# A graph attention layer on eight cores: single-tile loads at the start, four stages of the running maximum, other PSUM banks, another order of the closing steps

## The chip, the cores and the metric

The kernel runs on one Trainium2 chip, on all 8 of its cores, each with its own share of the output rows and no traffic between them. The time is that of the slowest core in device microseconds; a profile shows one execution, on its slowest core (core 1 here) unless another is named.

## What is computed

```python
Wh = h @ W_w.T                      # h: 8192 x 128
si = Wh @ a1;  sj = Wh @ a2
e = si[:, None] + sj[None, :]
e = jnp.where(e >= 0, e, 0.2 * e)
e_masked = jnp.where(adj == 0, -1e9, e)      # adj: 8192 x 8192, int32
alpha = softmax(e_masked, axis=1)            # 0 where a row is all masked
agg = alpha @ Wh
elu = jnp.where(agg > 0, agg, jnp.expm1(agg))
return layer_norm(h + elu, gamma, beta)
```

All numbers are float32. `adj` has about 9 neighbours a row and is read in full: 33.6 MB for one core.

## The kernel before, in words

**Who does what.** A core owns 1024 rows of the output, 8 blocks of 128 (`OWN`). The 8192 neighbours are 64 tiles of 128 (`NT`), turned so that the core's own come first. For a tile, the host has laid out `adj_t`: 128 partitions (neighbours) by 1024 columns (own rows), 4 KB a partition. Two tiles lie side by side, so that a pair is 8 KB a partition, 1 MB in all. x comes in 16 groups of four tiles, 258 KB each.

**The arithmetic.** With the running maximum M of sj, the softmax weight is a product of a part of the row, a part of the neighbour, and a maximum: VectorE makes `wgt` = min(max(p, g), mask), where p (128 x 1024, the same on all partitions, in PSUM) is exp(-0.8 * max(si + M, 0)), and g and q are exponentials of sj - M, one number per neighbour (`weights`, line 600). The mask's bits come straight from the int32 tile. ScalarE scales the tile of x by q (`scale_tile`, L459). TensorE multiplies: for each of the 8 blocks `wgt` of the block is the weight load and the scaled x with q as a 129th column is what moves (`product`, L293); f32 takes two matmul instructions. Sums stay in four PSUM banks (`acc`), parts of 3, 2, 2 and 1 blocks (`PARTS`).

**Stages.** M must cover every tile that uses it. sj of a group of x is found by VectorE (`score`, L554). The tiles are split in `STAGES`: 0 to 15, 16 to 39, 40 to 63. Before a stage ends, its successor's maximum is taken over all groups up to the successor's end: `part_max` on VectorE, `column_max` on TensorE (L299, a spread over partitions into PSUM), `whole_max` and `gaps`, two halves of `rises` (L583), `leaky` and `drops` on VectorE, at the tiles given by `MAX_AT`; `factors`, `p_half` (L418), `join` and, at the change, `rescale` (L453: 8 instructions that shrink the 8 blocks of `acc`) on ScalarE. The first product of each part in a new stage waits for the rescale of the part. The tables p of odd and even stages lie in `p_one` and `p_two` in turn, 1024 columns or two banks each, which also lend space to the spread of si (`spread`), the maximum's matmul, the widened gamma and beta (`widen_rows`, L306) and the last transposes and projections.

**Loads.** All are issued by SP in the order of `loads_of` on one queue: the constants, x groups 0 to 3, then pairs of adjacency tiles with x groups between them as `X_AT` says (key: the tile after which the group is scored). There are 20 tile buffers; a pair waits until VectorE has used the tiles that were in its buffers (`e_ready`). The last 12 tiles (`ENDS`) are loaded in two pieces: first blocks 0 to 4 of all twelve (2.5 KB a partition, "b"), then blocks 5 to 7 of all ("c", 1.5 KB).

**The end.** TensorE does blocks 0 to 4 of tiles 52 to 57, then waits for all twelve b pieces, and finishes block 0, 1, 2 and so on, six products each (`end_block`). In between the finished parts are turned and projected (`turn` L347, `project` L359). Behind the tiles, for each of the four parts: ScalarE takes the sums (L466), copies the transposed ones (L473), makes the exponential and the positive part (L481, L487); VectorE inverts the denominators (L626, L629), adds (L635, L644), takes statistics (L652, L658, L663), centres (L669) and, when GpSimd has the inverse deviation (L744), scales (L679); SP stores the part. The order across parts is written out by hand on each engine: on VectorE `scale` of part k-1 stands between the two additions of part k, and `invert` of part k+1 behind them.

**The start.** TensorE runs `warm` matmuls on zeros while x arrives. ScalarE keeps both halves of si (L494), which it copies out of `p_one`, because the first p is written there.

Of the kernel before, what the change touches and what calls it, by code (L numbers as in the profile page):

```python
# [32 lines left out]
SPANS = [(0, 5), (5, OWN)]  # L33
AHEAD = 4

STAGES = [(0, 16), (16, 40), (40, NT)]

XB = 4
GROUPS = [(t, XB) for t in range(0, NT, XB)]
FIRST_GROUPS = STAGES[0][1] // XB  # L40
X_AT = {1: 4, 3: 5, 5: 6, 7: 7, 9: 8, 10: 9, 14: 10, 18: 11, 22: 12, 26: 13, 30: 14, 34: 15}
MAX_AT = {10: 1, 34: 2}


def loads_of():

    order = [f"x{n}" for n in range(FIRST_GROUPS)] + ["a0"]
    for t in range(2, NT - ENDS, 2):
        for before in (t - 1, t):
            if before in X_AT:  # L50
                order.append(f"x{X_AT[before]}")
        order.append(f"a{t}")
        if t == 4:
            order.append("tail")
    for c in range(len(SPANS)):
        order += [f"{'bc'[c]}{t}" for t in range(NT - ENDS, NT)]
    return order
# [15 lines left out]
def gat_kernel(nc, x_flat, adj_t, a_and_w, w_t_and_rows, out):  # L73

    ctx = ExitStack()
    with ctx:  # L76
# [47 lines left out]
        v_ps = p_two[:, 0:2 * D]  # L124
        wide_ps = p_two[:, 0:2 * D]
        wt_sb = wgb_sb[:, 0:D]
        gamma_sb, beta_sb = (wide_sb[:, n, :] for n in range(2))

        def max_ps_of(s):

            return (p_two, p_two, p_one)[s][:, 512:512 + P]

# [8 lines left out]
        rows_ready = sem("rows_ready")  # L141
        adj_loaded = [sem(f"adj_loaded{k}") for k in range(BUFS // 2)]
        early_loaded = [sem(f'early_loaded{k}') for k in range(ENDS)]
        late_loaded = [sem(f'late_loaded{k}') for k in range(ENDS)]
# [79 lines left out]
        def _(sp):  # L224
            def load_x(n):
# [3 lines left out]
                    x_loaded[n], 16)  # L229

            def load_adj(t):
                if t >= BUFS:
# [24 lines left out]
            for load in loads_of():  # L257
                if load == "tail":
                    load_tail()
                elif load[0] == "x":  # L260
                    load_x(int(load[1:]))
                elif load[0] in "bc":
                    load_end(int(load[1:]), "bc".index(load[0]))
                else:
                    load_adj(int(load[1:]))
# [6 lines left out]
        def _(pe):  # L272
# [105 lines left out]
            for t in range(NT - ENDS):  # L378
                if t - 1 in MAX_AT:
                    column_max(MAX_AT[t - 1])  # L380
                if t == 8:
                    widen_rows()
                tile(t)
# [21 lines left out]
            end_block(6)  # L405
            end_block(7, 0, 4)
            turn(2)
            end_block(7, 4, BY_BLOCK)
            turn(3)
# [3 lines left out]
        @block.scalar  # L413
        def _(act):
            def p_half(s, h):

                act.wait_ge(rise_ready, 2 * s + h + 1)
                nc.scalar.activation((p_one, p_two)[s % 2][:, halves(h)], rise[:, halves(h)], ACT.Exp,  # L418
                                     scale=SLOPE - 1.0).then_inc(p_ready, 1)
# [71 lines left out]
            nc.scalar.copy(work[:, 0:2, :].rearrange("p n k -> p (n k)"), v_ps).then_inc(v_ready, 1)  # L491
            for h in range(2):
                act.wait_ge(si_wide, h + 1)
                nc.scalar.copy(si_sb[:, halves(h)], p_one[:, halves(h)]).then_inc(si_kept, 1)  # L494

            p_half(0, 0)
# [3 lines left out]
            p_half(0, 1)  # L500
            join(0)
            for t in range(1, STAGES[0][1]):
                scale_tile(t)
            act.wait_ge(rows_wide, 1)
            nc.scalar.copy(wide_sb[:, :, :].rearrange("p n k -> p (n k)"), wide_ps).then_inc(rows_ready, 1)  # L505
            act.wait_ge(rows_ready, 1)
            for s in (1, 2):
                t0, t1 = STAGES[s]
# [17 lines left out]
            positive(1)  # L526
            take_sums(2)
            take_sums(3)
            take_turned(2)
            take_turned(3)  # L530
# [5 lines left out]
        def _(dve):  # L536
# [41 lines left out]
            def rises(s, h):  # L578
                dve.wait_ge(si_kept, h + 1)
                if s > 0:  # L580

                    dve.wait_ge(p_ready, 2 * (s - 1) + h + 1)
                nc.vector.tensor_scalar(rise[:, halves(h)], si_sb[:, halves(h)], top_of(s), 0.0,  # L583
                                        ALU.add, ALU.max).then_inc(rise_ready, 1)
# [13 lines left out]
            def weights(t, part):  # L598
                s = stage_of(t)
                return nc.vector.scalar_tensor_tensor(out=wgt[:, t % SLOTS, part], in0=(p_one, p_two)[s % 2][:, part],  # L600
                                                      scalar=g_cols[:, t:t + 1],
# [3 lines left out]
            def tile(t):  # L605
# [4 lines left out]
                if t == STAGES[s][0] > 0:  # L610
                    dve.wait_ge(g_ready, s + 1)
                    dve.wait_ge(p_ready, 2 * (s + 1))
                dve.wait_ge(adj_loaded[t % BUFS // 2], 16 * (t // BUFS + 1))
                weights(t, slice(0, ROWS)).then_inc(e_ready, 1)
# [78 lines left out]
            dve.wait_ge(g_ready, 1)  # L693
            dve.wait_ge(adj_loaded[0], 16)
            for h in range(2):
# [29 lines left out]
            for k in range(len(PARTS)):  # L725
                add_exponential(k)
                if k > 0:
                    scale(k - 1)
                add_positive(k)
                if k + 1 < len(PARTS):  # L730
                    invert(k + 1)
                statistics(k)
                moments(k)
                variance(k)
                centre(k)
            scale(len(PARTS) - 1)

# [62 lines left out]
```

## Time and profile before

| | us |
|---|---|
| median of 3 runs | 149.32 (148.55 to 149.49) |
| profiled execution, its time | 149.24 |
| profiled execution, its span (first to last instruction, slowest core) | 147.7 |
| spans of the 8 cores | 146.7 to 147.7 |
| TensorE matmul busy | 132.1 (89%) |
| TensorE weight load busy | 125.5 (85%) |
| VectorE busy | 112.7 (76%) |
| ScalarE busy | 38.9 (26%) |

Busy time is a sum over stretches that are limited by different things. The core moved 38.62 MB by DMA. The time of an execution is its span plus 1.5 us around it. In the rows, "L293" is a line of the kernel; `SP` windows list no busy engine, only clock, DMA share and rate.

### The profile page before, as it was taken

What the parts mean: (1) busy time and instruction counts of PE and PEld (TensorE: products, weight loads), DVE (VectorE), ACT (ScalarE), POOL (GpSimd) and SP (SyncE); (2) the same over time, 40 slices, a digit from 0 to 9 for tenths busy, and PEclk for the clock granted to TensorE, in tenths of its full rate; (3) what the DMA queues carried; (4) which work ended last, traced back from release to release, by engine and by line L of the source; (5) the groups of instructions that cost most, each with busy time, mean ns of one, the idle gap of its engine ahead of it and who ended that gap; (6) DMA issues with size and microseconds to landing.
All of it is one profiled execution on the core that took longest, in us unless ns stands there. A gap on an engine that the chain in (4) does not pass through costs nothing.

```text
span 147.7 us, 2909 instructions; the slowest of 8 cores (146.7 to 147.7 us)
## 1 busy us (share of the span) xinstructions
PE 132.1 (89%) x1106; PEld 125.5 (85%) x1106; DVE 112.7 (76%) x296; ACT 38.9 (26%) x127; POOL 4.1 (3%) x12
## 2 busy tenths in 40 slices
PE   4978999996998999999999999999999999989600
PEld 2645899996998999999999999999999999979400
DVE  0495998786989978786969899876986499292592
ACT  3116920010017990000000174960000001451510
POOL 3000000000000000000000000000000000020111
PEclk9999999999999999999999999999999999999955
DMA  4899999999999999999999999999999982002011
GB/s 105 210 295 324 316 322 302 320 338 308 349 338 330 328 345 326 334 320 349 321 334 351 320 357 322 340 338 212 344 278 279 268 298 97 0 0 58 0 36 53
DMA packets 10893, 38.62 MB, mean 262 GB/s; under 512 B 1152, under 2 KB 3968, under 8 KB 7552
## 3 DMA queue, kind: packets, MB, share of 16 engines
q1 hardware_dynamic: 10880, 38.44, 81.2%
q8 instruction: 9, 0.15, 0.4%
q14 instruction: 4, 0.03, 0.1%
HBM read 37.91 MB, written 0.52 MB: 260 GB/s over the span
## 4 chain that ended last, share of the span: by engine, by line
PE 61%; DMA 16%; SPq 11%; DVE 4%; issue 3%; ACT 2%; POOL 0%; POOLq 0%; DVEq 0%
PE acc L293 59%; DMA adj_sb<-adj_t 16%; SPq L235 7%; SPq L228 4%; ACT work L481 1%; PE p_two L359 1%; DVE wgt L600 1%; DVE junk L554 1%; DVE work L679 1%; ACT agg L487 1%; POOL rstd L744 0%; PE p_one L359 0%; PE p_two L347 0%; POOLq L76 0%; SPq L247 0%
## 5 line engine op out<-in xcount | busy, mean ns | idle before, releaser
L293 PE MATMUL acc<-x_sb,wgt 128*128 128x129 f32 x896 | 102.7, 276 | 1.8 <-DVE wgt L600 1.7
L293 PEld LDWEIGHTS acc<-x_sb,wgt 128*128 128x128 f32 x896 | 101.1, 192 | 3.0 <-DVE wgt L600 2.6
L600 DVE SCALAR_TENSOR_TENSOR wgt<-p_one,g_cols,adj_sb 128x1024 f32<-128x1024 f32 (+3 forms) x53 | 51.5, 1017 | 11.3 <-DMA adj_sb<-adj_t 10.5
L600 DVE SCALAR_TENSOR_TENSOR wgt<-p_two,g_cols,adj_sb 128x1024 f32<-128x1024 f32 x24 | 30.0, 1278 | 6.1 <-DMA adj_sb<-adj_t 6.0
L459 ACT ACTIVATE x_sb<-x_sb,q_cols 128x128 f32<-128x128 f32 x56 | 16.9, 415 | 0.1
L293 PE MATMUL acc<-own_scaled,wgt 128*128 128x129 f32 x128 | 15.6, 279 | 1.0 <-DVE wgt L600 1.0
L293 PEld LDWEIGHTS acc<-own_scaled,wgt 128*128 128x128 f32 x128 | 14.7, 192 | 2.1 <-DVE wgt L600 1.1
L554 DVE CUSTOM_DVE_ANT_0 junk<-x_sb,work 128x128 f32<-128x128 f32 x64 | 14.5, 285 | 0.0
L425 ACT ACTIVATE g_cols<-gap 128x24 f32<-128x24 f32 (+1 forms) x3 | 0.7, 218 | 36.8 <-DVE gap L575 36.8
L466 ACT COPY sums<-acc 128x258 f32<-128x258 f32 (+2 forms) x4 | 1.5, 375 | 33.0 <-PE acc L293 33.0
L281 PE MATMUL acc<-zeros 128*128 128x387 bf16 x24 | 6.6, 419 | 1.9 <-POOL zeros L752 1.9
L744 POOL TENSOR_TENSOR rstd<-var_eps,minus_half 128x2 f32<-128x2 f32 (+2 forms) x4 | 3.0, 739 | 140.3 <-DVE var_eps L663 140.3
L542 DVE CUSTOM_DVE_ANT_0 junk<-x_sb,work 128x128 f32<-128x128 f32 x8 | 1.8, 286 | 5.7 <-ACT work L491 5.7
L281 PEld LDWEIGHTS acc<-zeros 128*128 128x128 bf16 x24 | 2.8, 119 | 3.7 <-POOL zeros L752 1.9
L554 DVE DVE_READ_ACCUMULATOR2_ANT s_cols<- 128x1 f32 x64 | 5.2, 82 | 0.0
L453 ACT ACTIVATE acc<-acc,shrink 128x129 f32<-128x129 f32 x16 | 4.3, 357 | 2.6 <-PE acc L293 2.6
L635 DVE SCALAR_TENSOR_TENSOR work<-work,x_sb 128x256 f32<-128x256 f32 (+2 forms) x4 | 1.7, 421 | 4.1 <-ACT work L481 4.1
L583 DVE TENSOR_SCALAR agg<-si_sb,top 128x512 f32<-128x512 f32 x6 | 2.9, 481 | 1.0 <-ACT si_sb L494 1.0
L505 ACT COPY wide_sb<-p_two 128x256 f32<-128x256 f32 x1 | 0.4, 372 | 11.5 <-PE p_two L306 11.5
L288 PEld LDWEIGHTS p_one<-ident,si_cols 128*128 128x128 f32 x16 | 2.3, 220 | 1.3 <-DVE si_cols L542 1.3
L418 ACT ACTIVATE p_one<-agg 128x512 f32<-128x512 f32 x4 | 2.4, 599 | 2.2 <-DVE agg L583 2.2
L679 DVE SCALAR_TENSOR_TENSOR work<-work,rstd,wide_sb 128x128 f32<-128x128 f32 x8 | 2.4, 346 | 0.6 <-POOL rstd L744 0.4
(57 smaller groups left out, 46.4 us busy)
## 6 DMA issues: line engine op xcount, KB each, us to landing
adj_sb<-adj_t SPq DMA_DIRECT2D x26, 1024.0 KB, 26.3
x_sb<-x_flat SPq DMA_DIRECT2D x16, 258.0 KB, 19.6
adj_sb<-adj_t SPq DMA_DIRECT2D x12, 320.0 KB, 22.7
adj_sb<-adj_t SPq DMA_DIRECT2D x12, 192.0 KB, 11.9
out<-work SPq DMA_DIRECT2D x2, 128.0 KB, 1.8
out<-work SPq DMA_DIRECT2D x1, 192.0 KB, 3.3
aw_sb<-a_and_w SPq DMA_DIRECT2D x1, 65.0 KB, 1.9
wgb_sb<-w_t_and_rows SPq DMA_DIRECT2D x1, 65.0 KB, 14.4
```

The costliest lines, as they stand in the source:

```text
L228: sp.dma_start(x_sb[:, first:first + count, :].rearrange("p b k -> p (b k)"), rows).then_inc(x_loaded[n], 16)
L235: sp.dma_start(adj_sb[:, t % BUFS:t % BUFS + 2, :].rearrange("p a r -> p (a r)"), adj_t[t // 2, :, :, :].rearrange("p a r -> p (a r)")).th ...
L281: nc.tensor.matmul(acc[:, n % BANKS, 0:3 * DB], zeros[:, 0:P], zeros[:, :], start=True, stop=True, skip_group_check=True)
L293: return nc.tensor.matmul(acc_of(b), wgt[:, t % SLOTS, b * P:(b + 1) * P], table_of(t), start=False, stop=t == NT - 1, skip_group_check=True)
L418: nc.scalar.activation((p_one, p_two)[s % 2][:, halves(h)], rise[:, halves(h)], ACT.Exp, scale=SLOPE - 1.0).then_inc(p_ready, 1)
L453: nc.scalar.activation(acc_of(b), acc_of(b), ACT.Copy, scale=shrink[:, s, b:b + 1]).then_inc(rescaled, 1)
L459: nc.scalar.activation(table_of(t)[:, 0:D], x_sb[:, t, 0:D], ACT.Copy, scale=q_cols[:, t:t + 1]).then_inc(scaled, 1)
L554: ins = nc.vector.tensor_tensor_reduce(junk[:, n % 2, k, :], x_sb[:, t, 0:D], v2_row, 1.0, 0.0, ALU.mult, ALU.add, s_cols[:, t:t + 1])
L583: nc.vector.tensor_scalar(rise[:, halves(h)], si_sb[:, halves(h)], top_of(s), 0.0, ALU.add, ALU.max).then_inc(rise_ready, 1)
L600: return nc.vector.scalar_tensor_tensor(out=wgt[:, t % SLOTS, part], in0=(p_one, p_two)[s % 2][:, part], scalar=g_cols[:, t:t + 1], in1=ad ...
L679: nc.vector.scalar_tensor_tensor(out=work[:, b, :], in0=work[:, b, :], scalar=rstd[:, b:b + 1], in1=beta_sb[:, :], op0=ALU.mult, op1=ALU.a ...
L744: nc.gpsimd.tensor_tensor(rstd[:, b0:b1], var_eps[:, b0:b1], minus_half[:, b0:b1], ALU.pow).then_inc(rstd_ready, 1)
```

## The change

The first 16 adjacency tiles are loaded one by one (rows of 4 KB), each with a semaphore of its own. There are four stages, 0 to 15, 16 to 31, 32 to 47, 48 to 63; `X_AT` and `MAX_AT` follow, so that x groups are loaded and scored later. The load of W and of gamma and beta (`tail`) comes right behind tile 0, and the matmuls that widen gamma and beta come before tile 2 instead of 8, into `p_one`. The even stages' table p lies in `p_two` and the odd ones' in `p_one`; ScalarE keeps the second half of si only after the first tile's work, and VectorE reads that half from PSUM for the first table. At the end block 7 is cut 3 and 3 around the transpose of part 2 instead of 4 and 2, ScalarE copies the transposed part 2 before it takes the sums of part 3, and VectorE scales part 1 and inverts part 2 when it has centred part 1.

```diff
--- before.py
+++ after.py
@@ -32,26 +32,29 @@
 BY_BLOCK = 6
 SPANS = [(0, 5), (5, OWN)]
 AHEAD = 4
-
-STAGES = [(0, 16), (16, 40), (40, NT)]
+FIRST_PAIR = 16
+
+STAGES = [(0, 16), (16, 32), (32, 48), (48, NT)]
 
 XB = 4
 GROUPS = [(t, XB) for t in range(0, NT, XB)]
 FIRST_GROUPS = STAGES[0][1] // XB
-X_AT = {1: 4, 3: 5, 5: 6, 7: 7, 9: 8, 10: 9, 14: 10, 18: 11, 22: 12, 26: 13, 30: 14, 34: 15}
-MAX_AT = {10: 1, 34: 2}
+X_AT = {1: 4, 4: 5, 7: 6, 10: 7, 16: 8, 19: 9, 22: 10, 26: 11, 32: 12, 35: 13, 38: 14, 42: 15}
+MAX_AT = {10: 1, 26: 2, 42: 3}
 
 
 def loads_of():
 
-    order = [f"x{n}" for n in range(FIRST_GROUPS)] + ["a0"]
-    for t in range(2, NT - ENDS, 2):
+    order = [f"x{n}" for n in range(FIRST_GROUPS)] + ["a0", "tail"]
+    for t in range(1, FIRST_PAIR):
+        if t - 1 in X_AT:
+            order.append(f"x{X_AT[t - 1]}")
+        order.append(f"a{t}")
+    for t in range(FIRST_PAIR, NT - ENDS, 2):
         for before in (t - 1, t):
             if before in X_AT:
                 order.append(f"x{X_AT[before]}")
         order.append(f"a{t}")
-        if t == 4:
-            order.append("tail")
     for c in range(len(SPANS)):
         order += [f"{'bc'[c]}{t}" for t in range(NT - ENDS, NT)]
     return order
@@ -122,13 +125,13 @@
         rise = agg[:, :, :].rearrange("p b k -> p (b k)")
         v1_row, v2_row = (work[:, n, :] for n in range(2))
         v_ps = p_two[:, 0:2 * D]
-        wide_ps = p_two[:, 0:2 * D]
+        wide_ps = p_one[:, 0:2 * D]
         wt_sb = wgb_sb[:, 0:D]
         gamma_sb, beta_sb = (wide_sb[:, n, :] for n in range(2))
 
         def max_ps_of(s):
 
-            return (p_two, p_two, p_one)[s][:, 512:512 + P]
+            return (p_two, p_one, p_two, p_one)[s][:, 512:512 + P]
 
 
         turn_ps = [(p_two, p_two, p_one, p_two)[k][:, 0:512] for k in range(len(PARTS))]
@@ -140,6 +143,7 @@
         rows_wide = sem("rows_wide")
         rows_ready = sem("rows_ready")
         adj_loaded = [sem(f"adj_loaded{k}") for k in range(BUFS // 2)]
+        one_loaded = [sem(f'one_loaded{k}') for k in range(FIRST_PAIR)]
         early_loaded = [sem(f'early_loaded{k}') for k in range(ENDS)]
         late_loaded = [sem(f'late_loaded{k}') for k in range(ENDS)]
         consts_ready = sem("consts_ready")
@@ -228,6 +232,9 @@
                 sp.dma_start(x_sb[:, first:first + count, :].rearrange("p b k -> p (b k)"), rows).then_inc(
                     x_loaded[n], 16)
 
+            def load_one(t):
+                sp.dma_start(adj_sb[:, t, :], adj_t[t // 2, :, t % 2, :]).then_inc(one_loaded[t], 16)
+
             def load_adj(t):
                 if t >= BUFS:
 
@@ -261,6 +268,8 @@
                     load_x(int(load[1:]))
                 elif load[0] in "bc":
                     load_end(int(load[1:]), "bc".index(load[0]))
+                elif int(load[1:]) < FIRST_PAIR:
+                    load_one(int(load[1:]))
                 else:
                     load_adj(int(load[1:]))
             for k in range(len(PARTS)):
@@ -378,7 +387,7 @@
             for t in range(NT - ENDS):
                 if t - 1 in MAX_AT:
                     column_max(MAX_AT[t - 1])
-                if t == 8:
+                if t == 2:
                     widen_rows()
                 tile(t)
 
@@ -403,19 +412,24 @@
             pe.wait_ge(end_ready, 2 * ENDS)
             end_block(5)
             end_block(6)
-            end_block(7, 0, 4)
+            end_block(7, 0, 3)
             turn(2)
-            end_block(7, 4, BY_BLOCK)
+            end_block(7, 3, BY_BLOCK)
             turn(3)
             project(2)
             project(3)
 
         @block.scalar
         def _(act):
+            def keep(h):
+
+                act.wait_ge(si_wide, h + 1)
+                nc.scalar.copy(si_sb[:, halves(h)], p_one[:, halves(h)]).then_inc(si_kept, 1)
+
             def p_half(s, h):
 
                 act.wait_ge(rise_ready, 2 * s + h + 1)
-                nc.scalar.activation((p_one, p_two)[s % 2][:, halves(h)], rise[:, halves(h)], ACT.Exp,
+                nc.scalar.activation((p_two, p_one)[s % 2][:, halves(h)], rise[:, halves(h)], ACT.Exp,
                                      scale=SLOPE - 1.0).then_inc(p_ready, 1)
 
             def factors(s):
@@ -489,22 +503,20 @@
 
             act.wait_ge(v_done, 1)
             nc.scalar.copy(work[:, 0:2, :].rearrange("p n k -> p (n k)"), v_ps).then_inc(v_ready, 1)
-            for h in range(2):
-                act.wait_ge(si_wide, h + 1)
-                nc.scalar.copy(si_sb[:, halves(h)], p_one[:, halves(h)]).then_inc(si_kept, 1)
-
+            keep(0)
             p_half(0, 0)
             factors(0)
             join_own()
             scale_tile(0)
             p_half(0, 1)
             join(0)
+            keep(1)
             for t in range(1, STAGES[0][1]):
                 scale_tile(t)
             act.wait_ge(rows_wide, 1)
             nc.scalar.copy(wide_sb[:, :, :].rearrange("p n k -> p (n k)"), wide_ps).then_inc(rows_ready, 1)
             act.wait_ge(rows_ready, 1)
-            for s in (1, 2):
+            for s in range(1, len(STAGES)):
                 t0, t1 = STAGES[s]
                 factors(s)
                 p_half(s, 0)
@@ -525,8 +537,8 @@
             exponential(1)
             positive(1)
             take_sums(2)
+            take_turned(2)
             take_sums(3)
-            take_turned(2)
             take_turned(3)
             for k in (2, 3):
                 exponential(k)
@@ -576,11 +588,17 @@
                                         ALU.subtract).then_inc(gap_ready, 1)
 
             def rises(s, h):
-                dve.wait_ge(si_kept, h + 1)
+                if s == 0 and h == 1:
+
+                    dve.wait_ge(si_wide, 2)
+                    si = p_one[:, halves(1)]
+                else:
+                    dve.wait_ge(si_kept, h + 1)
+                    si = si_sb[:, halves(h)]
                 if s > 0:
 
                     dve.wait_ge(p_ready, 2 * (s - 1) + h + 1)
-                nc.vector.tensor_scalar(rise[:, halves(h)], si_sb[:, halves(h)], top_of(s), 0.0,
+                nc.vector.tensor_scalar(rise[:, halves(h)], si, top_of(s), 0.0,
                                         ALU.add, ALU.max).then_inc(rise_ready, 1)
 
             def leaky(s):
@@ -597,7 +615,7 @@
 
             def weights(t, part):
                 s = stage_of(t)
-                return nc.vector.scalar_tensor_tensor(out=wgt[:, t % SLOTS, part], in0=(p_one, p_two)[s % 2][:, part],
+                return nc.vector.scalar_tensor_tensor(out=wgt[:, t % SLOTS, part], in0=(p_two, p_one)[s % 2][:, part],
                                                       scalar=g_cols[:, t:t + 1],
                                                       in1=adj_sb[:, t % BUFS, part].bitcast(U32),
                                                       op0=ALU.max, op1=ALU.min)
@@ -610,7 +628,10 @@
                 if t == STAGES[s][0] > 0:
                     dve.wait_ge(g_ready, s + 1)
                     dve.wait_ge(p_ready, 2 * (s + 1))
-                dve.wait_ge(adj_loaded[t % BUFS // 2], 16 * (t // BUFS + 1))
+                if t < FIRST_PAIR:
+                    dve.wait_ge(one_loaded[t], 16)
+                else:
+                    dve.wait_ge(adj_loaded[t % BUFS // 2], 16 * ((t - FIRST_PAIR) // BUFS + 1))
                 weights(t, slice(0, ROWS)).then_inc(e_ready, 1)
 
             def end_tile(t, c):
@@ -691,7 +712,7 @@
             rises(0, 1)
 
             dve.wait_ge(g_ready, 1)
-            dve.wait_ge(adj_loaded[0], 16)
+            dve.wait_ge(one_loaded[0], 16)
             for h in range(2):
                 dve.wait_ge(p_ready, h + 1)
                 weights(0, halves(h)).then_inc(half_ready, 1)
@@ -724,15 +745,18 @@
             invert(0)
             for k in range(len(PARTS)):
                 add_exponential(k)
-                if k > 0:
+                if k in (1, 3):
                     scale(k - 1)
                 add_positive(k)
-                if k + 1 < len(PARTS):
+                if k in (0, 2):
                     invert(k + 1)
                 statistics(k)
                 moments(k)
                 variance(k)
                 centre(k)
+                if k == 1:
+                    scale(1)
+                    invert(2)
             scale(len(PARTS) - 1)
 
         @block.gpsimd
```

## Rows read from the trace of the kernel before

**Rows 1.** The page's 40 slices: granted clock and DMA share

```profile
PEclk9999999999999999999999999999999999999955
DMA  4899999999999999999999999999999982002011
```

**Rows 2.** Chain of waits in order of time: start us, us, what

```profile
18.52 23.21 DMA adj_sb<-adj_t
...
46.16 36.22 PE acc L293 x320
...
82.60 42.36 PE acc L293 x376
```

**Rows 3.** Windows, matmuls of L293: stretch, us, busy (count), clock, DMA share, GB/s

```profile
50.00:80.00 30.00, 30.00 (x271) 1.00 0.99 334
```

**Rows 4.** Timeline of VectorE, 14 to 50 us: start, us, what [idle before]

```profile
25.17 2.48 DVE L600 SCALAR_TENSOR_TENSOR wgt<-p_one,g_cols,adj_sb 128x1024 f32<-128x1024 f32 x2 [0.53 <-DMA adj_sb<-adj_t]
...
34.64 1.28 DVE L600 SCALAR_TENSOR_TENSOR wgt<-p_one,g_cols,adj_sb 128x1024 f32<-128x1024 f32 x1 [1.75 <-DMA adj_sb<-adj_t]
...
41.82 1.28 DVE L600 SCALAR_TENSOR_TENSOR wgt<-p_one,g_cols,adj_sb 128x1024 f32<-128x1024 f32 x1 [0.39 <-DMA adj_sb<-adj_t]
...
46.02 2.46 DVE L600 SCALAR_TENSOR_TENSOR wgt<-p_two,g_cols,adj_sb 128x1024 f32<-128x1024 f32 x2
```

**Rows 5.** Windows: stretch, us, clock, DMA share, GB/s moved

```profile
0.00:10.00 10.00, 1.00 0.77 196
10.00:20.00 10.00, 1.00 0.98 315
20.00:30.00 10.00, 1.00 0.98 315
30.00:40.00 10.00, 1.00 0.98 328
40.00:50.00 10.00, 1.00 1.00 335
...
75.00:95.00 20.00, 1.00 1.00 338
...
105.00:120.00 15.00, 1.00 0.99 288
```

**Rows 6.** Timeline of all engines at the end of the tiles, core 1

```profile
118.04 8.00 DVE L600 SCALAR_TENSOR_TENSOR wgt<-p_one,g_cols,adj_sb 128x640 f32<-128x640 f32 x14 [1.78 <-DMA adj_sb<-adj_t]
124.11 0.48 ACT L466 COPY sums<-acc 128x387 f32<-128x387 f32 x1 [25.60 <-PE acc L293]
```

**Rows 7.** Windows of TensorE on core 4, 118.5 to 119.5 us

```profile
118.50:119.00 0.50, 0.28 (x3) 1.00 0.96 317
119.00:119.50 0.50, 0.00 (x1) 1.00 0.94 347
```

**Rows 8.** Timeline of all engines, closing arithmetic, core 1

```profile
138.30 0.71 PE L359 MATMUL p_one<-wgb_sb,num_t 128*128 128x128 f32 x4
...
140.05 0.61 DVE L679 SCALAR_TENSOR_TENSOR work<-work,rstd,wide_sb 128x128 f32<-128x128 f32 x2
140.57 0.42 DVE L644 SCALAR_TENSOR_TENSOR agg<-agg,work 128x256 f32<-128x256 f32 x1
```

**Rows 9.** Timeline of all engines around the first table, core 1

```profile
12.30 0.59 ACT L494 COPY si_sb<-p_one 128x512 f32<-128x512 f32 x1 [3.49 <-PE p_one L288]
...
14.45 2.33 PE L293 MATMUL acc<-own_scaled,wgt 128*128 128x129 f32 x16 [0.71 <-DVE wgt L600]
```

**Rows 10.** The page's groups: ScalarE's rescale, VectorE's rise

```profile
L453 ACT ACTIVATE acc<-acc,shrink 128x129 f32<-128x129 f32 x16 | 4.3, 357 | 2.6 <-PE acc L293 2.6
...
L583 DVE TENSOR_SCALAR agg<-si_sb,top 128x512 f32<-128x512 f32 x6 | 2.9, 481 | 1.0 <-ACT si_sb L494 1.0
```

**Rows 11.** Windows of TensorE on core 6 after its last operation

```profile
138.40:139.40 1.00, 0.00 (x0) 1.00 0.00 0
139.30:141.30 2.00, 0.00 (x0) 0.58 0.23 65
```

## Prediction

> **What bounds the kernel now.** I read the slices of the page first. From the third slice to the thirty-second the DMA engines are full (9 in tenths), and TensorE's granted clock is full until the last two slices [rows 1]. So two candidates stand beside each other, and the share of busy time can't choose. The chain of waits, read second, changes hands: one DMA wait of 23.21 us up to 41.7 us, then matmuls only, 36.22 us and 42.36 us, then the closing arithmetic [rows 2]. The pace of the matmuls comes from one long window: 271 matmul instructions in 30 us, of which two or three stand at its edges, so 30/268.5 = 0.1117 us for one [rows 3]. An f32 product is two of them (0.2234 us), a tile of 8 blocks sixteen (1.788 us). 64 tiles cost 114.4 us of TensorE.
>
> Third, VectorE before 50 us. It makes the weights of a tile in 1.28 us, and waits for adjacency tiles: 0.53 us ahead of tile 6, 1.75 ahead of tile 10, 0.39 ahead of tile 14; tile 16 starts at 46.02 [rows 4]. TensorE follows at once: what it starts at 46.16 is tile 15 (320 instructions are tiles 15 to 34, and the maximum's matmul before tile 35 ends them). It would have been at tile 15 26.8 us after its first product at 14.45 [rows 9], at 41.3; it has lost 4.9 us there.
>
> Fourth, whether the transfers follow a law that I can carry over. The windows move 1.96 MB by 10 us, 5.11 by 20, 8.26 by 30, 11.54 by 40 and 14.89 by 50 [rows 5]. A tile is 0.524 MB, a group of x 0.264, each constant block 0.067. Up to tiles 10 and 11 the queue holds 12 tiles, 10 groups and both constants, 9.07 MB, moved at 32.5 us; VectorE starts tile 10 at 34.64, 2.1 us later. Up to tiles 14 and 15 it is 11.43 MB, moved at 39.7; tile 14 starts at 41.82, again 2.1 later [rows 4, 5]. So a tile comes 2.1 us after its last byte's turn, in queue order.
>
> Last, the place where the two streams meet again. At the end TensorE needs the first five blocks of all last twelve tiles before block 0 can be finished. VectorE waits for the 11th of them until 118.04, then makes two (0.80 us apart), so the 12th is ready at 119.65. The sums of blocks 0 to 2 are taken at 124.11, and they are 18 products, 4.02 us, so TensorE began them at 120.1 [rows 6]. It arrives there by its own pace: tile 16 at 47.95, 36 tiles (64.4), maximum and rescale (about 0.6), 30 products (6.7) give 119.6. A tie within half a microsecond. Core 4 shows which of the two binds: there TensorE is idle for some 0.7 us in 118.5 to 119.5, waiting for the same tiles [rows 7]. **So a TensorE that comes earlier finds this wait, and the last early-part tile of the DMA stream bounds the kernel.** What follows it (66 products, transposes, projections, closing arithmetic) is a fixed piece of 28 us.
>
> **The change part by part.**
>
> Loads of one tile up to tile 15, and groups of x later (four instead of six by tile 10, eight instead of nine by tile 14). Through tiles 16 and 17 the queue now holds 18 tiles, 9 groups and both constants: 11.95 MB, moved at 41.2, there at 43.3 if bytes move as before; plus VectorE's 1.28 that is 44.6. The other tiles before it are no later than TensorE needs them (tile 10: 7.75 MB, moved at 28.4, there at 30.5, weights at 31.8; TensorE needs it at 31.6 to 32.3).
>
> The price of half-size rows: 16 tiles go in 2048 rows of 4 KB instead of 1024 of 8 KB. The lower bound is nothing, or even 0.5 us less, since a share of 0.98 leaves 2% of 25 us. Where only pairs move the rate is 338 GB/s; where the last tiles' short rows (2.5 and 1.5 KB) move it is 288 [rows 5]. All of the 8.39 MB at 288 would be 4.3 us more: the upper bound. In between: 10 to 30 us moves a quarter of its bytes as x, in 2 KB rows, at 315; taking 322 for the stretch up to 50 us, x alone would be at some 282, that is 20 ns a row more than its bytes, and 1024 further rows on 16 engines cost 1.3 us. But x rows are not a round number of bytes, and 4 KB lies nearer to 8 than to 1.5. I take half of it, 0.6 us.
> This paragraph can be skipped. The Trainium skill (DMA: Bandwidth & Descriptors, Measured) asks for transfers of at least 1 MiB, which speaks against halving them; its HBM Reference (Specifications) puts a core's share at about 358 GB/s when both of a pair stream, by which the rows' own cost could hide behind memory. The trace's 338 is just under that share and so agrees with the second. By the second the sum below is 0.6 us less, by the first alone it goes towards the upper bound.
>
> SP issues eight more loads of about 0.5 us each while it is far ahead of the queue; the first tile still comes before it is used. Nothing.
>
> Other banks for the first table. ScalarE copies the second half of si from 12.30 (0.59), and only then makes the first half of p, and TensorE's first product starts at 14.45 [rows 9]. Now the first half of p goes ahead of that copy and VectorE reads si from PSUM: 0.7 to 1.0 us earlier. TensorE starts that much earlier, but the next tiles are bound by arrival. Worth nothing at the end. The matmuls for gamma and beta move from tile 8 to tile 2 (0.45 us either way); their load now stands behind the first tile, moved at 1.72 MB, before 10 us, so tile 2 doesn't wait.
>
> A fourth stage. ScalarE's 8 rescales are 0.357 us each [rows 10], cut into parts that follow the blocks; TensorE loses about 0.35 us to one set, and 0.2 to a maximum's matmuls. VectorE gets two `rise` halves of 0.48 [rows 10] and six small ones, 2.2 us, in tiles 42 to 47, ahead of further waits for transfers, such as the 1.78 us that end at 118.04 [rows 6]. All of this falls on TensorE's lead, not on the end: 0 as long as the lead lasts, 0.55 if it doesn't. The rescale touches sums only, so it must be no cheaper than the two of now.
>
> TensorE then has tile 16 at 44.6 + 0.6 = 45.2, against 47.95: a lead of 2.7. It reaches the meeting point at 45.2 + 64.4 + 1.1 + 6.7 = 117.4 and waits for the 12th tile, ready at 119.65 + 0.6 = 120.25. The lead is a wait of 2.8 us there. On the path: +0.6.
>
> The closing arithmetic. The transposed block pair is now copied before the last sums instead of after them, so its projection, which began at 138.30, follows the last transpose: 0.15 earlier. VectorE's last scaling of part 1 (140.05, 0.61 for two) stands between the addition of the exponential and the positive part, at 140.57 [rows 8]. Gone from there, the addition is bound by ScalarE's second positive part, at 140.07 with the 0.15. That is 0.50 earlier, and everything behind it in the chain follows. The moved scaling and the reciprocals lie under TensorE's last products. The fourth product half (3 and 3 instead of 4 and 2) ends at the same time. On the path: -0.5.
>
> **The sum.** +0.6 - 0.5 = +0.1 on a span of 147.7; the profiled execution took 149.24, its span and 1.5 us around it, and is 0.1 below the median of 149.32. So 149.24 + 0.1 = 149.3. A measurement of this kernel tells about 1% from no change, 1.5 us: no change.
>
> **Rivals.**
>
> The clock falls in the new wait (slower). TensorE would stand still 2.8 us in one piece, longer than any gap after its first product now. On core 6 TensorE is done before 138.4, and the granted clock of the two microseconds from 139.3 is 0.58, mostly the 1.2 GHz level (0.5): it fell between 1 and 2 us after the last operation [rows 11]; core 4 kept 1.0 over 0.7 us [rows 7]. At 1.2 GHz an instruction takes 0.223 instead of 0.112. No row shows how long it would last; if 3 us of the work behind the wait run so, 1.5 us are lost: 150.8, and 153.3 with all 18 products and more. It decides from a wait of about 1.2 us on. Against it: other cores keep the clock longer, and small waits up to tile 42 may eat the lead. The Trainium skill (TensorE: Matmul & The Clock Gate, HAM oscillation) tells of kernels whose DMA waits bring the clock down; the trace agrees only in what follows the last matmul.
>
> The lead carries to the end (faster). If the early-part tiles come as much earlier as VectorE consumes, since loads wait for freed buffers, TensorE keeps 2.7 less 0.55: 149.3 - 0.6 - 2.15 = 146.5. For it: the lead is real. Against: a DMA share of 0.98 to 1.00 everywhere leaves nothing to speed up [rows 5], and core 4 waited [rows 7].
>
> Short rows at full price: 1.3 us up to 4.3, so 150.0 to 153.0, 151 taken. For it: 288 GB/s where rows are short [rows 5].
>
> **How the numbers follow.** Forecast 0.50, clock 0.25, lead 0.15, short rows 0.10. The forecast's own range is 148.3 to 150.2. Of the forecast 0.05 lies under 147.8, of clock and rows 0.10 within 1%: faster 0.20, same 0.55, slower 0.25. The range 147.0 to 151.6 leaves out most of the lead case and the far part of clock and rows.
>
> **What would show it.** Right: tile 16's weights near 45 us; a TensorE gap of 2 to 3 us that ends with a DMA wait of VectorE near 120; the 12th tile 0 to 1.3 us later than 119.65; the last products end at 138.3; from them to the end 0.5 us less than now; the DMA rate of 5 to 40 us down by up to 2%. Wrong: no gap before block 0 (the lead was never there, or it is carried), the 12th tile ready before 119, a granted clock of 0.5 between 117 and 125, or a closing chain that is not shorter.

## The result, and the profile after

The changed kernel takes 154.0 us in the median of four runs (153.91 to 154.29); before takes 149.41 beside it. The ratio is 1.0318, with a 95% interval of 1.027 to 1.0367. It is 3.2% slower, 4.6 us. The profiled execution has a span of 152.0 us on its slowest core, core 0. In some executions of any version the cores of one die run at a lower granted clock and take some per cent longer; medians here are over all executions, ratios and their intervals leave those out.

First the slices of the page, and then windows with the DMA share and rate (the columns of [rows 5]):

```profile
PEclk9999999999999999999999999999999999999995
DMA  7789999999999999999999999999999970001101
```

```profile
5.00:10.00 5.00, 1.00 0.90 212
10.00:20.00 10.00, 1.00 1.00 327
20.00:30.00 10.00, 1.00 0.97 259
30.00:35.00 5.00, 1.00 1.02 336
35.00:40.00 5.00, 1.00 0.97 265
40.00:50.00 10.00, 1.00 0.99 357
```

The DMA share says nothing new: the engines are as full as before. The rate does. Where single tiles move it is now good (327, 336), now bad (212, 259, 265), against 315 to 328 in [rows 5] (before moves 289 in 5 to 10 us). The share is the time that packets take, not what they carry in it: 0.97 goes with 259 GB/s here and 0.98 with 315 before. The same three dips are on all eight cores at the same times.

VectorE's timeline, the answer to [rows 4]:

```profile
38.92 1.28 DVE L618 SCALAR_TENSOR_TENSOR wgt<-p_two,g_cols,adj_sb 128x1024 f32<-128x1024 f32 x1 [2.99 <-DMA adj_sb<-adj_t]
41.92 1.28 DVE L618 SCALAR_TENSOR_TENSOR wgt<-p_two,g_cols,adj_sb 128x1024 f32<-128x1024 f32 x1 [1.71 <-DMA adj_sb<-adj_t]
...
49.44 1.28 DVE L618 SCALAR_TENSOR_TENSOR wgt<-p_one,g_cols,adj_sb 128x1024 f32<-128x1024 f32 x1 [0.86 <-DMA adj_sb<-adj_t]
...
73.26 1.28 DVE L618 SCALAR_TENSOR_TENSOR wgt<-p_one,g_cols,adj_sb 128x1024 f32<-128x1024 f32 x1 [0.85 <-DMA adj_sb<-adj_t]
```

These are tiles 11, 12, 16 and 28. Tile 16 comes at 49.44 instead of 46.02, where 44.6 to 45.2 was forecast. The chain of waits (start, us, what) answers to [rows 2]:

```profile
44.98 28.18 DMA adj_sb<-adj_t
...
74.60 27.31 PE acc L302 x240
101.91 0.22 PE p_one L308 x2
102.14 27.91 PE acc L302 x248
```

DMA holds the chain until 73.2, not 41.7. From 74.60, tile 28, TensorE goes at its own pace as before, but it is late: in the kernel before, from tile 16 at 47.95, it was at tile 28 at about 69.7. The 4.9 us that it lacks there are carried to the end: the sums of blocks 0 to 2 are taken at 129.19 instead of 124.11 [rows 6].

**Bytes don't explain it alone.** By 73.2 us the core has moved 21.6 MB (13.95 in the first row, 7.63 in the second):

```profile
0.00:50.00 50.00, 1.00 0.94 279
50.00:73.20 23.20, 1.00 0.99 329
```

Tile 28 needs 19.03 MB of the queue. So it is used 2.6 MB, 7.7 us, after its last byte's turn (19.03 MB are reached at 65.5 us). The 2.1 us of lag that the prediction carried over from before have grown to almost four times that. Before, the same sum at tile 26 (18.5 MB in the queue, VectorE waits until 63.14) gives 19.3 MB moved and 2.3 us:

```profile
0.00:50.00 50.00, 1.00 0.94 298
50.00:63.10 13.10, 1.00 0.98 335
```

What grew can be seen in the landing events. A load leaves 16 of them in the trace, as many as the core has DMA engines, and VectorE waits for all 16. The versions in the table are those of the experiments below; "pitch" is the distance in memory from the start of one row to that of the next. Worked out from these events, the time from the first to the last signal of a load, mean over the loads that land in a stretch and over the eight cores, in us:

```
                                   10-20  25-35  45-60  80-100  105-120
before                               1.3    2.6    2.9     3.7      5.8
after                                2.0    4.6    8.2     8.6      8.2
singles on the kernel before         1.9    4.1    7.0     6.9      6.9
pairs back                           1.9    2.4    3.0     4.2      5.2
singles, contiguous (pitch 4 KB)     2.2    2.6    3.1     4.0      4.6
singles, pitch 12 KB                 2.0    2.2    2.8     3.8      4.4
singles, pitch 8 KB, from a copy     1.7    3.8    9.0     9.2      8.3
```

The slow stretches don't slow all engines alike. The spread made before 45 us is still there at 100, when no single tiles have moved for long: I read it as some engines that fell behind and, as all stay busy, don't catch up. The events don't tell which engine signals, so that it is the same ones each time is not shown. A tile is there when the last of its 16 signals is.

The closing steps. Taking of the last sums and VectorE's last instruction, before and after:

```profile
137.70 0.27 ACT L466 COPY sums<-acc 128x129 f32<-128x129 f32 x1 [1.19 <-PE acc L293]
...
145.15 0.35 DVE L679 SCALAR_TENSOR_TENSOR work<-work,rstd,wide_sb 128x128 f32<-128x128 f32 x1 [0.44 <-POOL rstd L744]
```

```profile
142.80 0.27 ACT L480 COPY sums<-acc 128x129 f32<-128x129 f32 x1 [0.30 <-PE acc L302]
...
145.13 0.43 DVE L665 SCALAR_TENSOR_TENSOR agg<-agg,work 128x256 f32<-128x256 f32 x1
...
149.72 0.35 DVE L700 SCALAR_TENSOR_TENSOR work<-work,rstd,wide_sb 128x128 f32<-128x128 f32 x1 [0.44 <-POOL rstd L768]
```

From 7.45 to 6.92 us: 0.53 less, and the same 0.5 less on each of the eight cores. 5.1 later at blocks 0 to 2 and 0.5 back is the 4.6 us of the result.

### The profile page after: what moved, and what is told of

Read it like the earlier page. It is cut to its first block, busy times and chain, and to the rows that moved or that the text cites. A ratio compares the mean times of both kernels' runs of the same rounds, so it can differ in the third digit from the quotient of the medians.

```text
span 152.0 us, 2947 instructions; the slowest of 8 cores (149.3 to 152.0 us)
## 1 busy us (share of the span) xinstructions
PE 133.5 (88%) x1108; PEld 126.2 (83%) x1108; DVE 115.2 (76%) x304; ACT 42.8 (28%) x141; POOL 4.1 (3%) x12
## 4 chain that ended last, share of the span: by engine, by line
PE 44%; DMA 35%; SPq 10%; DVE 4%; issue 2%; ACT 2%; POOL 0%; POOLq 0%; DVEq 0%
PE acc L302 42%; DMA adj_sb<-adj_t 35%; SPq L236 6%; SPq L232 3%; DVE wgt L618 3%; ACT work L495 1%; PE p_two L368 1%; ACT agg L501 1%; POOL rstd L768 0%; PE p_two L356 0%; POOLq L79 0%; PE p_one L368 0%; SPq L254 0%; DVE agg L665 0%; DVE stats L673 0%
## 5 line engine op out<-in xcount | busy, mean ns | idle before, releaser
L302 PE MATMUL acc<-x_sb,wgt 128*128 128x129 f32 x896 | 104.3, 276 | 5.1 <-DVE wgt L618 4.9
L618 DVE SCALAR_TENSOR_TENSOR wgt<-p_two,g_cols,adj_sb 128x1024 f32<-128x1024 f32 (+1 forms) x33 | 40.5, 1248 | 11.7 <-DMA adj_sb<-adj_t 11.3
L618 DVE SCALAR_TENSOR_TENSOR wgt<-p_one,g_cols,adj_sb 128x1024 f32<-128x1024 f32 (+2 forms) x44 | 41.1, 988 | 7.0 <-DMA adj_sb<-adj_t 7.0
L439 ACT ACTIVATE g_cols<-gap 128x16 f32<-128x16 f32 x4 | 0.8, 211 | 60.5 <-DVE gap L587 60.5
L467 ACT ACTIVATE acc<-acc,shrink 128x129 f32<-128x129 f32 x24 | 6.4, 356 | 3.2 <-PE acc L302 3.2
L432 ACT ACTIVATE p_two<-agg 128x512 f32<-128x512 f32 x4 | 2.4, 597 | 5.1 <-DVE agg L601 5.1
```

The source lines that it names most:

```text
L302: return nc.tensor.matmul(acc_of(b), wgt[:, t % SLOTS, b * P:(b + 1) * P], table_of(t), start=False, stop=t == NT - 1, skip_group_check=True)
L432: nc.scalar.activation((p_two, p_one)[s % 2][:, halves(h)], rise[:, halves(h)], ACT.Exp, scale=SLOPE - 1.0).then_inc(p_ready, 1)
L467: nc.scalar.activation(acc_of(b), acc_of(b), ACT.Copy, scale=shrink[:, s, b:b + 1]).then_inc(rescaled, 1)
```

## The experiments

Each ratio is to the kernel before on the same chip, with its 95% interval.

### Which part costs: singles alone, and all but the singles

The kernel before with single loads only (each has a semaphore of its own, as in the change):

```diff
+            def load_one(t):
+                sp.dma_start(adj_sb[:, t, :], adj_t[t // 2, :, t % 2, :]).then_inc(one_loaded[t], 16)
...
         order.append(f"a{t}")
+        if t < FIRST_PAIR:
+            order.append(f"a{t + 1}")
```

> The kernel before with only the first 16 tiles loaded one by one. Theory A (the single loads are slow and hold back some DMA engines): 153 to 154.5 us, DMA rate near 260 GB/s in 20 to 30 us, the 12th early piece ready some 4 to 5 us later than before. Rival B (the four stages and the later x groups cost it): within 0.5 us of before. Rival C (both needed, for instance x groups between singles): in between, 150 to 152.

Measured: 154.82 us, ratio 1.039 (1.037 to 1.041). The stretch of 20 to 30 us moves

```profile
20.00:30.00 10.00, 1.00 0.99 264
```

and the sums of blocks 0 to 2 are taken at 129.20, as after the change. Theory A holds: the single loads are the whole loss, and more than it: 5.6 us (154.82 against 149.24), just over the 154.5 that were expected. The path is not quite the one that was expected: the 12th early piece is ready at 121.4 to 123.4 us over the eight cores, against 118.0 to 119.7 before, some 3.4 us later and not 4 to 5, and TensorE doesn't wait for it on any core. It has lost its time at the tiles ahead.

The changed kernel with pairs:

```diff
-FIRST_PAIR = 16
+FIRST_PAIR = 0
...
-    for t in range(1, FIRST_PAIR):
-        if t - 1 in X_AT:
-            order.append(f"x{X_AT[t - 1]}")
-        order.append(f"a{t}")
-    for t in range(FIRST_PAIR, NT - ENDS, 2):
+    for t in range(2, NT - ENDS, 2):
```

> The changed kernel with the first 16 tiles loaded as pairs again; everything else of the change stays. Theory A: 148.3 to 149.3 us, since the closing order gives 0.5 to 0.8 and the fourth stage falls on TensorE's lead; DMA rate over 320 GB/s from 20 us on. Rival B (stages and x order): 153 to 154. The clock rival of the prediction: a TensorE wait of 2 to 3 us before block 0 and a clock of 0.5 behind it, 150 to 151.

Measured: 147.7 us, ratio 0.989 (0.983 to 0.995), so 1.1% faster than before, somewhat better than expected. Rival B falls. This run also shows the meeting point of the prediction. Windows of TensorE (busy, count, clock) and its timeline on core 1:

```profile
117.00:118.00 1.00, 0.87 (x8) 1.00 0.96 336
118.00:119.00 1.00, 0.00 (x0) 1.00 0.93 341
119.00:120.00 1.00, 0.47 (x4) 1.00 0.78 289
```

```profile
94.70 23.17 PE L298 MATMUL acc<-x_sb,wgt 128*128 128x129 f32 x204
119.53 0.71 PE L298 MATMUL acc<-x_sb,wgt 128*128 128x129 f32 x4 [1.65 <-DVE wgt L614]
```

TensorE arrives at 117.9 (117.4 was worked out) and stands for 1.65 us until the 12th early piece. Its clock stays at 1.00, so the clock rival doesn't come in here. Core 1 starts its first product 1.3 us later than the others of this run, as its clock was at half in 11.5 to 15; the lead covers that, as the wait before block 0 shows. Its span (146.9) stands out from 144.6 to 145.5 because its 12th piece is ready at 119.5. On the seven other cores it is ready at 117.0 to 118.0: four of them wait 0.4 to 0.8 us before block 0, and three don't wait.

### Why the single loads are slow

Is it the row of 4 KB, or twice as many loads, or how the rows lie in memory? In the shared array a row of 4 KB is followed by 4 KB of the other tile: pitch 8 KB. The host can lay the 16 tiles out otherwise, at no cost to the chip; rows, loads and order stay.

```diff
-                sp.dma_start(adj_sb[:, t, :], adj_t[t // 2, :, t % 2, :]).then_inc(one_loaded[t], 16)
+                sp.dma_start(adj_sb[:, t, :], adj_one[t, :, :]).then_inc(one_loaded[t], 16)
```

> The changed kernel, first 16 tiles still one by one in rows of 4 KB, but read from a copy in memory where each tile is contiguous (row pitch 4 KB instead of 8). Theory A1 (the skipped half rows in memory make the loads slow): like e2, 148.3 to 149.5 us, rate over 320 GB/s in 20 to 30 us. Theory A2 (rows of 4 KB, or twice as many loads): 153 to 154, rate near 260 GB/s there.

Measured: 148.32 us, ratio 0.9945 (0.992 to 0.997).

```profile
20.00:30.00 10.00, 1.00 1.01 329
```

Theory A1 holds. In the stretch that was slow, rows of 4 KB and eight more loads cost nothing: 329 GB/s beside 326 with pairs. A small loss comes later: in 45 to 50 us this run moves 300 GB/s (mean of eight cores) and the run with pairs 344, and TensorE has 0.2 to 1.7 us of waits in 50 to 100 us where it has none with pairs. Why is open, and the times don't tell the two apart (0.9945 and 0.989, with intervals that meet). Then two copies with padding in each row:

```diff
-    adj_one = given("adj_one", [FIRST_PAIR, P, ROWS], I32)
+    adj_one = given("adj_one", [FIRST_PAIR, P, 3 * ROWS], I32)
...
-                sp.dma_start(adj_sb[:, t, :], adj_one[t, :, :]).then_inc(one_loaded[t], 16)
+                sp.dma_start(adj_sb[:, t, :], adj_one[t, :, 0:ROWS]).then_inc(one_loaded[t], 16)
```

> The changed kernel; the single tiles come from a copy with 4 KB of data and 8 KB of padding in each row (pitch 12 KB). Theory A1a (any skipping in memory slows the loads): as the change, 153 to 155 us, 260 GB/s in 20 to 30 us. Theory A1b (it is the pitch of 8 KB, a power of two, that puts all rows on part of the memory's channels): as with contiguous singles, 148 to 149 us.

> Control of the run with pitch 12 KB: the same copy with 4 KB of padding (pitch 8 KB), so every single tile reads the first half of its rows. Both theories: as the change or worse, 153 to 156 us. If it is near 148.3 instead, neither pitch nor skipping is the cause, but something in reading odd and even tiles of the shared array.

Measured: pitch 12 KB 148.3 us, ratio 0.993 (0.991 to 0.995); pitch 8 KB 156.45 us, ratio 1.047 (1.044 to 1.050). The windows of the first and of the second:

```profile
10.00:20.00 10.00, 1.00 0.99 324
20.00:30.00 10.00, 1.00 1.00 332
```

```profile
10.00:20.00 10.00, 1.00 0.98 254
20.00:30.00 10.00, 1.00 0.96 278
```

So skipping is not it: with 8 KB skipped after each row the loads are as fast as without a gap. Half rows at a pitch of 8 KB are slow. When all are first halves the loss is larger than when first and second halves alternate: by 50 us the cores have moved 13.1 MB in the mean, against 13.9 after the change and 15.0 before it. (On three cores, the slowest among them, TensorE's clock was at half in 54 to 57 us, an estimated 1.6 us of their time by the sum shown further down for core 3; the cores without that still take 152.4 to 153.1, against 149.3 to 152.0 after the change.) That fits rows which all fall on the same part of the memory's channels, with some DMA engines hit harder; the channels themselves no run shows. The Trainium skill (DMA: Bandwidth & Descriptors, Latency and other measured facts, HBM row pitch at large powers of two) tells of a like case: copies at a pitch of 512 KiB ran at 207 GB/s, at 2 MiB at 164 and at 4 MiB at 103, 4 KB added to the pitch of 4 MiB brought them to 214, and channel aliasing is given there as an inference. The runs agree in kind, at a pitch of 8 KB with half of each row read, and with 4 KB more as the cure.

### The end pieces lie the same way

The pieces of the last twelve tiles (2.5 and 1.5 KB of each 8 KB) have the same pitch, in the kernel before too. Contiguous copies for them:

```diff
-                sp.dma_start(adj_sb[:, t % BUFS, span(c)], adj_t[t // 2, :, t % 2, span(c)]).then_inc(end_sem(t, c), 16)
+                sp.dma_start(adj_sb[:, t % BUFS, span(c)], (adj_b, adj_c)[c][t - (NT - ENDS), :, :]).then_inc(end_sem(t, c), 16)
```

> The kernel before, with the early and late pieces of the last twelve tiles read from copies in memory where each piece is contiguous (row pitch 2.5 and 1.5 KB instead of 8). Theory A (reading part of each row in memory is what slows loads): the rate of 105 to 120 us rises from 288 to over 320 GB/s and the 12th early piece is ready by 118 instead of 119.65; but TensorE arrives at 119.6 by its own pace, so only 0.3 to 0.6 us less, 148.7 to 149.1 us. Rival (short rows are slow in themselves): no change of rate, within 0.2 us of before.

Measured: 149.16 us, ratio 0.999 (0.996 to 1.002). The rate of 105 to 120 us is 309 GB/s against 288 [rows 5], but here the transfers run out inside that window. Where both kernels still load, it is, before and in this run:

```profile
105.00:115.00 10.00, 1.00 1.00 290
```

```profile
105.00:115.00 10.00, 1.00 1.01 337
118.00:120.00 2.00, 1.00 0.48 177
```

So pieces of 2.5 and 1.5 KB at full rate, as was expected of theory A (over 320). The 12th early piece is ready at 114.8 to 116.4 us over the eight cores, some 3.6 us earlier than before in the mean. The transfers are faster and the time is not, against the 0.3 to 0.6 us that were expected: TensorE has no lead to use it with, and in the kernel before it was the later of the two on all cores but core 4. With pairs and the changed stages it has a lead:

> The changed kernel with pairs for the first 16 tiles and contiguous copies of the end pieces. Theory of the meeting point (in the version with pairs TensorE arrives before block 0 at 117.9 and waits 1.65 us for the 12th piece): that wait shrinks with the earlier piece, 146.0 to 147.0 us, and no TensorE gap over 0.5 us at 118. Rival (the pieces arrive no earlier): 147.7, same wait.

Measured: 146.93 us, ratio 0.984 (0.981 to 0.988). TensorE's wait at the meeting point is 0.46 us on the profiled core, and on the seven others there is none:

```profile
117.86 5.18 PE L298 MATMUL acc<-x_sb,wgt 128*128 128x129 f32 x44 [0.46 <-DVE wgt L614]
```

This is the version that beats both kernels: the change, its single loads taken back, its end pieces laid out apart. With single loads, also from a contiguous copy:

> The changed kernel with its single tiles, now from a contiguous copy, and the end pieces from contiguous copies too. By the meeting point: like the run with pairs and contiguous ends, 146.5 to 147.3 us. If single loads are worth something once they are not slow: 0.3 us or more below that run's 0.984. If rows of 4 KB still cost: 0.3 or more above it.

Measured: 147.11 us, ratio 0.986 (0.982 to 0.990). The same as with pairs; loading tiles one by one is worth nothing even where it costs nothing.

### The stages and the closing steps by themselves

```diff
-STAGES = [(0, 16), (16, 40), (40, NT)]
+STAGES = [(0, 16), (16, 32), (32, 48), (48, NT)]
...
-MAX_AT = {10: 1, 34: 2}
+MAX_AT = {10: 1, 26: 2, 42: 3}
```

(with the change's `X_AT`; the last transposes and projections swap banks, since the fourth table lies in `p_two`)

> The kernel before with only the four stages and their later x groups (pairs as before; the last stage's table lies in the other banks, so the last transposes and projections swap banks too). Theory: the lead comes from the later x groups. TensorE reaches block 0 at about 118 and waits there over 1 us for the 12th early piece, ready near 119.5; so only 0.2 to 0.8 us less, 148.6 to 149.2. Rival 1 (the lead comes from the first table's banks): TensorE arrives at 119.5 as before, no wait. Rival 2 (the fourth rescale and maximum cost on the path): 149.8 to 150.3.

Measured: 148.59 us, ratio 0.991 (0.989 to 0.994). On the profiled core the first product starts at 14.43, as in [rows 9], and TensorE still has its lead and waits for the 12th piece:

```profile
94.22 23.17 PE L293 MATMUL acc<-x_sb,wgt 128*128 128x129 f32 x204
118.06 4.17 PE L293 MATMUL acc<-x_sb,wgt 128*128 128x129 f32 x35 [0.68 <-DVE wgt L600]
```

It arrives at 117.4, over 2 us before the kernel before does. The lead is made by the later x groups, not by the first table's banks, and the fourth stage is paid out of it. The wait is shorter than the 1 us expected since the 12th piece is ready at 117.1 to 118.2 on all cores, not near 119.5. Six cores wait for it, 0.2 to 1.0 us. Last, the closing steps:

```diff
-            end_block(7, 0, 4)
+            end_block(7, 0, 3)
             turn(2)
-            end_block(7, 4, BY_BLOCK)
+            end_block(7, 3, BY_BLOCK)
...
-                if k > 0:
+                if k in (1, 3):
                     scale(k - 1)
...
+                if k == 1:
+                    scale(1)
+                    invert(2)
```

(ScalarE's copy of the transposed part 2 also moves ahead of the sums of part 3.)

> The kernel before with only the closing steps of the change (block 7 cut 3 and 3, transposed part 2 copied first, part 1 scaled and part 2 inverted before the additions of part 2). Prediction's step: 0.5 us less, 148.8 to 149.0; from the last product to the end of the span 9.5 us instead of 10.0. Rival (hidden anyway, or a later wait takes its place): within 0.15 us of before.

Measured: 149.05 us, ratio 0.9988 (0.9963 to 1.0012). The chain behind the last sums is shorter on every reading of it:

```profile
137.99 0.27 ACT L466 COPY sums<-acc 128x129 f32<-128x129 f32 x1 [0.30 <-PE acc L293]
...
144.92 0.35 DVE L679 SCALAR_TENSOR_TENSOR work<-work,rstd,wide_sb 128x128 f32<-128x128 f32 x1 [0.44 <-POOL rstd L747]
```

6.93 us, against 7.45, and the same on all eight cores. But the last sums are 0.3 us later on this core, which had waited 0.36 us for the 12th early piece, and the whole is not told from no change. The 0.5 us are shown in the trace, not in the time.

## Why the prediction was wrong

It forecast 149.3 us, no change, and a range up to 151.6; it is 154.0. The step that failed is the price of half-size rows: +0.6 us on the path, between nothing and 4.3. In its place stand 5.1 us at the meeting point. By itself the term is 5.6 us on the kernel before (the run with single loads only) and some 6.4 us in the changed one (ratio 1.032 against 0.989 with pairs), where it first eats the lead: above the upper bound in both.

Two things were wrong in it. I took the price as one of short rows, from x in 2 KB rows and the end pieces. Rows of 4 KB lost nothing where the change's are slow (contiguous: 329 GB/s), and what the end pieces' 288 GB/s lack against 338 was their pitch of 8 KB, as the contiguous copies show (337 against 290). The row was read; its cause was given to the wrong property. And I added bytes only: a tile comes 2.1 us after its last byte's turn. That lag grows with the spread of a load's landings (2.9 us before and 8.2 after, of those that land in 45 to 60 us), and it went to 7.7. With the bytes alone (0.9 MB less by 50 us, 2.7 us) I estimate between 151 and 152.

That two streams meet at block 0 was right, but in the changed kernel TensorE doesn't wait there: it is starved up to 73 us, then arrives late at its own pace, on every core 1 to 3 us after the 12th early piece (ready at 120.9 to 123.0). The forecast wait before block 0 is absent, one of the signs that I had named for a lead that was never there.

Point by point. That a lead ends in a wait before block 0: shown on five of eight cores with pairs back (arrival at 117.9 for 117.4 on core 1) and on six with the stages alone. That the two streams tie there before the change was read from core 1; over the cores the 12th piece is ready at 118.0 to 119.7, only core 4 waits, and pieces some 3.6 us earlier brought nothing. The lead from later x groups, some 2.7 us: shown, by the run with the stages alone. The fourth stage at 0 while the lead lasts: not contradicted there. The first table's banks, worth nothing at the end: TensorE starts its first product at 13.88 instead of 14.45, and the runs with pairs and with the stages alone don't show a gain of it beyond their intervals. Closing steps, -0.5: measured -0.53 in the trace. The sum without the single loads would have been 149.3 - 0.6 = 148.7; with pairs it is 147.7. The sum held the 12th piece at core 1's 119.65; with pairs it is ready at 117.0 to 118.0 on seven cores, and the sums of blocks 0 to 2 are taken at 122.2 in the mean of the cores, against 123.7 before. That 1.5 us covers the missing 1 us.

The rivals. The lead that is carried to the end did not happen in the changed kernel, where there was none. With pairs or the stages alone a good part of it is carried: those 1.5 us, of 2.15 in the rival's sum. Whether the pieces came earlier because buffers came free earlier is not shown, as in the run with the closing steps alone, without any lead, they are ready at 116.6 to 120.0. With contiguous end pieces it was 146.93 after 147.7, whose intervals overlap. "Short rows at full price" came nearest and was still too low (150.0 to 153.0, 4.3 us at its edge), with the wrong cause. The clock rival is in the changed kernel, in another place than I put it. On core 3, windows of TensorE:

```profile
28.00:31.00 3.00, 3.00 (x28) 1.00 1.00 308
31.00:34.00 3.00, 0.70 (x5) 0.96 1.03 362
34.00:37.00 3.00, 3.00 (x16) 0.50 1.00 231
37.00:40.00 3.00, 3.00 (x28) 0.97 0.99 291
```

After 2.3 us without a product in 31 to 34 the granted clock of 34 to 37 is 0.50. One instruction starts every 0.215 us there (0.223 was worked out), so 14 start where 27 would at 0.112: 1.5 us. (The counts of the windows take in those at the edges.) It doesn't decide the time, as core 0 keeps its clock up to the closing steps and is slower (152.0 us against 151.4). In the run with pitch 8 KB from a copy the same happens on three cores, and core 0, the slowest, is among them. The rival let the clock fall from a wait of about 1.2 us on. That is not borne out: it stayed full through 1.65 us with pairs back, 2.05 us on core 0 of the changed kernel and 2.91 us on core 1 of the run with pitch 8 KB from a copy.

## What to carry to other kernels

Before a load is cut, look at what the cut does to the addresses: not only how long a row is, but its pitch in memory. A half row at a pitch of 8 KB cost 5.6 us here, and the same row, contiguous or at 12 KB, cost nothing that the time tells; the host can choose the layout for nothing. A DMA share near 1.0 is no proof that the queue is as good as it gets; read the rate, and the spread of a load's landings, which is paid at every later load and not only while the slow ones move. Read a tie between two streams on all cores, not on the slowest alone. And removing one wait only shows the next: the contiguous end pieces brought the 12th piece some 3.6 us forward and nothing in time alone (0.999), and perhaps 0.5% once TensorE had a lead (0.989 to 0.984, which the intervals don't tell apart).

## What was not expected of the hardware

A spread over the DMA engines, once made, stays while all are busy: 8.2 us at 45 to 60, 8.6 at 80 to 100, when no single tiles have moved for long. Single tiles at pitch 8 KB alternate between full rate (327 to 336 GB/s on core 0) and 212 to 265 in stretches of 5 to 10 us, at the same time on all cores. The length of one standstill doesn't tell whether TensorE's clock falls: it fell 0.1 to 1.5 us behind standstills of 2.30 us (core 3 after the change) and of 1.89, 2.08 and 2.31 us (three cores of the run with pitch 8 KB from a copy), and stayed full through others of 2.05 and 2.91 us.
